# Full attention in row tiles of 32: paired maxima, two score banks, and maxima moved by DMA

## The chip, the cores and the metric

The kernel runs on one core of a Trainium2 chip. The metric is the time of one execution on the device in microseconds (us), as the median of several runs. A profile is one execution taken by the hardware profiler; its engines are TensorE (PE, with its weight loads as PEld), VectorE (DVE), ScalarE (ACT), GpSimd (POOL) and SyncE (SP, which here only issues DMAs).

## What is computed

The input is 16 sequences of 512 tokens with 128 features. Six stages follow one another, each with a layer norm ahead and a residual: a mixture of experts (8 experts, 2 per token), an attention over a window of 32 keys, the first mixture again, a second mixture of experts, a full attention, and the second mixture again. The change is in the full attention:

```python
zn = (z - mu) / sqrt(var + 1e-5) * ln_w + ln_b
qkv = (zn @ W_qkv + b_qkv).reshape(b, n, 3, H, DH)       # H = 16 heads of DH = 8
scores = einsum('bhqd,bhkd->bhqk', q, k) * scale
attn = softmax(scores, axis=-1)                          # over all 512 keys
msa = einsum('bhqk,bhkd->bhqd', attn, v)
out = z + msa.transpose(0, 2, 1, 3).reshape(b, n, d) @ W_proj + b_proj
```

## The kernel before, in words

**Order.** Each engine has its own program, written out by hand, and they meet by semaphores. Every engine runs its own instructions strictly in that order. The functions `attention(a)` hold the two attentions; `a == 1`, `full`, is the one that matters. All its loops run over steps `t` (a sequence each) and 16 positions `p` in a step. The 16 heads are four groups of four heads (`HG = 4`); position p is group p // 4 and block of 128 tokens p % 4.

**Splitting.** Queries and keys are kept in half precision as a high and a low part. A head's 8 dimensions become 24 rows (`QR`): high x high, high x low, low x high. Four heads fill 96 rows (`QROWS`). `q3` holds the queries of a group so, all four heads one above the other. The keys stand in `kz` strips, one per head, 96 rows high, with the 24 rows of that head filled and the others zero. Rows 96 to 99 of `q3` hold the four heads' negative row maxima, and `kz` has a one in the row of its head, so that the score matmul (100 rows) gives scores less their maximum.

**A position on TensorE** (the loop at the end of the PE program). For each head `part` 0 to 3: `maxima` (line 626) for the position eight ahead, then `scores` (line 647). Then `values` (lines 678) of the position before, four heads in four column tiles of the array, and then `hook`, which has a small piece of other work for nearly every p: p 0 turns the normed input, 1 the router's positions, 2 the values' projection, 3, 6, 10, 14 turn an output, 4, 8, 12 (`max_rows`, line 502 through `turn`) turn the maxima of a group, 5 turns the attention's output, 7 projects it, 9 and 11 project queries and keys, 13 and 15 serve the router. `middle` does `max_rows` of group 1 at position 3, between its heads 0 and 2. All hooks of the full attention write one PSUM bank, `TB`, and `take` waits until its last reader is done.

**PSUM.** Three banks for maxima (`MX0`, `NMX`), three for scores in the full attention (`SC0`, `NSC`), one for values, one `TB`. A maxima matmul waits for the reduction three before it, a score matmul for the exponential three before it.

**VectorE** reduces each maxima bank to one column (line 1383): two heads, then its own hook for the position before, then two heads, then `late`. **ScalarE** starts a position with the copies that belong to the hook of the position before (after hook 0, 4, 8, 12 and 13 two copies; after 2, 5, 9, 11 one; after the others none, or the router's small exponential), then does four exponentials (line 926). Its `max_rows` writes the turned maxima, negated, into rows 96 to 99 of `q3`. **SP** stores the projected parts to DRAM and loads them back as strips for the next sequence; it also fetches expert outputs.

Of the kernel before, what the change touches and what calls it, by code (L numbers as in the profile page):

```python
# [24 lines left out]
QROWS = HG * QR  # L25
VC = 16
# [21 lines left out]
MX0, SC0, PVB, TB = 0, 3, 6, 7  # L48
TB2 = 5
NMX, NSC = 3, [2, 3]  # L50
# [5 lines left out]
def build(nc, x, Wq, bq, Wk, bk, Wv, bv, Wo, bo, rw0, w1, w3, w2, lnw, lnb, Wqkv, bqkv, Wproj, bproj,  # L56
# [17 lines left out]
    with ctx:  # L74
# [16 lines left out]
        kzf = w0[:].bitcast(F16).rearrange("p (r j t) -> p r j t", r=KR, j=HG)  # L91
# [67 lines left out]
        mxs = sb("mxs", [P, 2, NT, QROWS + NH])  # L159
        rec = sb("rec", [P, NT, HG])  # L160
# [101 lines left out]
        s_mr = sem("neg_max_rows_ready")  # L262
        s_sc = sem("scores_in_psum")
# [30 lines left out]
        def maxes(a, m, p):  # L294
            return (m * POS + p) * 2 if a == 0 else SEQS * POS * 2 + (m * POS + p) * HG
# [35 lines left out]
        def strip(a, n, h):  # L331
            return (kzf if a else kzw)[:, (n * NG + h // HG) % KR, h % HG]
# [5 lines left out]
        def _(sp):  # L338
# [75 lines left out]
            def attention(a):  # L414
                kz = kzf if a else kzw
# [11 lines left out]
                def q_strips(n):  # L427
# [4 lines left out]
                    for j in range(HG):  # L432
                        sp.dma_start(q3[QR * j:QR * (j + 1), n % 2], src[j]).then_inc(s_q3, 16)

                def k_strips(n, half):
# [8 lines left out]
                    at = (n * NG + half * HALF) % KR  # L444
                    for j in range(HG):
                        sp.dma_start(kz[QR * j:QR * (j + 1), at:at + HALF, j],
                                     src[j][:, half * HALF:(half + 1) * HALF]).then_inc(s_k3[half], 16)
# [9 lines left out]
                for t in range(-4, SEQS):  # L457
# [34 lines left out]
        def _(pe):  # L492
# [114 lines left out]
            def attention(a):  # L607
# [8 lines left out]
                def maxima(m, p, part):  # L616
# [4 lines left out]
                    r, u = slice(0, QROWS), maxes(a, m, p) + part  # L621
                    if u >= NMX:
# [8 lines left out]
                    for i in range(2):  # L631
# [3 lines left out]
                                 strip(a, m, p)[r, b * P - WIN + lo:(b + 1) * P], start=False, stop=i == 1)  # L635
                    ins.then_inc(s_ms, 1)

                def scores(s, p, part):
                    if p % HG == 0 and part == 0:
                        pe.wait_ge(s_mr, group(a, s, p // HG))  # L640
# [3 lines left out]
                    o = PS[:, SC0 + u % NSC[a]]  # L644
                    if full:
                        g, kt = p // NT, p % NT
                        mm(o, strip(a, s, g * HG + part)[r, kt * P:(kt + 1) * P], q3[r, s % 2, g], start=True, stop=True)\  # L647
                            .then_inc(s_sc, 1)
                        return
                    g = p // HG  # L650
                    if part == 0:
                        mm(o, identb[:], maskd[:].unsqueeze(1).broadcast_to([P, NT, P]), start=True, stop=False)
                        for b in range(NT):
                            c = slice(b * P, (b + 1) * P)
                            ins = mm(o[:, c], strip(a, s, p)[r, c], q3[r, s % 2, g, c], start=False, stop=b == NT - 1)  # L655
                    else:
                        o = o[:, 0:(NT - 1) * WIN]
                        mm(o, identb[:], maskp[:].unsqueeze(1).broadcast_to([P, NT - 1, WIN]), start=True, stop=False)
                        for b in range(1, NT):
                            for j in range(HG):  # L660
                                ins = mm(o[ST * j:ST * (j + 1), (b - 1) * WIN:b * WIN],
                                         strip(a, s, g * HG + j)[r, b * P - WIN:b * P],
# [47 lines left out]
                def max_rows(m, g):  # L710
                    take(TB, s_mr, group(a, m, g))
                    pe.wait_ge(s_mx, maxes(a, m, (g + 1) * HG))
                    for k in range(NT):
                        ins = turn(PS[0:QROWS + HG, TB], mxs[:, m % 2, k, g * HG:g * HG + QROWS + HG], P, ident[:], k * P)
# [26 lines left out]
                def middle(t, p):  # L741
                    if p == 3 and valid(t):
# [79 lines left out]
        def _(eng):  # L822
# [23 lines left out]
            def routers(f):  # L846
                for i in range(SEQS + 1):
# [9 lines left out]
                    if i >= 8 and i - 8 < KR and f % 2 == 0:  # L857
                        kz = kzf if f else kzw
                        if f == 0:
                            eng.wait_ge(s_con, ALL_CONSTS)  # L860
                        ins = copy(kz[:, i - 8], kpat[:].unsqueeze(2).broadcast_to([P, HG, kz.shape[3]]))
                        if i - 8 == KR - 1:
# [655 lines left out]
```

## Time and profile before

| what | value |
|---|---|
| median of 3 runs | 3360.81 us (3353.99 to 3362.09) |
| time of the profiled execution | 3352.22 us |
| its span, first to last instruction | 3350.1 us |
| TensorE, VectorE, ScalarE, GpSimd busy | 78%, 53%, 44%, 49% of the span |
| mean granted clock of TensorE, as a share of 2.4 GHz | 0.913 |

The profiled execution is 2.1 us longer than its span, and 8.6 us below the median of the runs. Busy shares are means over stages with different limits: expert layers, where TensorE multiplies weights, routers, where the other engines work, and the two attentions. A matmul's row gives its duration to the end of its result, but the next one can start earlier.

### The profile page before, as it was taken

Reading aid. Unit: us, or ns where it says so; the run is one execution under the profiler, and the core shown is the slowest. Engines: PE = TensorE matmul, PEld = TensorE weight load, DVE = VectorE, ACT = ScalarE, POOL = GpSimd, SP = SyncE. Lnnn points to the kernel's source line nnn. Section 1 sums busy time; section 2 is a strip of 40 time slices with the busy share of each in tenths; the row PEclk is TensorE's granted clock in tenths of the full one; section 3 lists DMA queues with packets and bytes.
Section 4 is the critical chain, followed back from the end, with each engine's and each line's share of the span. In section 5 each row is a group of like instructions: output and inputs, shape, how many; then the busy total and the mean of one; then the engine's idle time right before and its main releaser. Section 6 shows DMA issues by size and latency. Waiting matters only on the chain.

```text
span 3350.1 us, 70350 instructions
## 1 busy us (share of the span) xinstructions
PE 2598.4 (78%) x22942; PEld 1681.8 (50%) x22942; DVE 1766.4 (53%) x5466; ACT 1478.0 (44%) x3114; POOL 1640.8 (49%) x1870
## 2 busy tenths in 40 slices
PE   2229867888888859952279969999999999959991
PEld 1226655666666646632268843333333333328881
DVE  3433325655555433346522238888888887732224
ACT  1213323444444423321234526666766666634450
POOL 5755554565654345557745562544535342134551
PEclk9999988999999979975589979999999999979996
DMA  8122222222221133222222221111111111012225
GB/s 157 45 62 75 77 81 78 67 69 68 67 70 53 33 87 102 78 81 87 63 75 72 75 76 44 39 50 38 51 43 43 51 32 38 18 31 69 74 74 162
DMA packets 264271, 222.58 MB, mean 66 GB/s; under 512 B 66278, under 2 KB 244460, under 8 KB 263404
## 3 DMA queue, kind: packets, MB, share of 16 engines
q1 hardware_dynamic: 229372, 146.98, 16.5%
q0 software_dynamic: 34560, 71.11, 6.6%
q8 instruction: 209, 3.42, 0.4%
q14 instruction: 130, 1.06, 0.1%
HBM read 114.00 MB, written 107.53 MB: 66 GB/s over the span
## 4 chain that ended last, share of the span: by engine, by line
PE 59%; another core or an unknown queue 10%; DVE 10%; issue 8%; ACT 5%; DMA 3%; SPq 3%; POOL 2%; ACTq 0%; POOLq 0%; DVEq 0%
PE PS L498 11%; PE PS L589 10%; PE PS L502 7%; PE PS L678 7%; PE PS L647 5%; PE PS L626 5%; ACT arena L826 2%; PE PS L696 2%; PE PS L630 2%; DVE mxs L1383 2%; DVE xr L1183 2%; PE PS L634 2%; PE PS L524 2%; PE PS L655 1%
## 5 line engine op out<-in xcount | busy, mean ns | idle before, releaser
L926 ACT ACTIVATE arena<-PS 128x512 f32<-128x512 f32 (+1 forms) x1344 | 699.6, 586 | 345.2 <-PE PS L647 149.6
L1069 POOL DMA_INDIRECT slot_inputs<-xs,slots x512 | 508.9, 994 | 667.0 <-DVE slots L1250 505.3
L1076 POOL DMA_INDIRECT choice_outputs<-arena x568 | 545.4, 960 | 521.3 <-DVE arena L1355 237.9
L1383 DVE TENSOR_REDUCE mxs<-PS 128x1 f32<-128x512 f32 x1024 | 653.1, 684 | 156.3 <-PE PS L626 137.5
L626 PE MATMUL PS<-w,q 96*128 96x512 f16 x1024 | 395.9, 388 | 25.3 <-DVE mxs L1383 20.9
L647 PE MATMUL PS<-q,w 100*128 100x512 f16 x1024 | 389.6, 383 | 18.7 <-ACT arena L926 18.4
L1386 DVE TENSOR_REDUCE mxs<-PS 128x2 f32<-128x320 f32 x512 | 245.0, 489 | 262.4 <-PE PS L634 193.9
L826 ACT ACTIVATE arena<-PS 128x256 f16<-128x256 f32 (+2 forms) x586 | 256.0, 448 | 223.7 <-PE PS L502 114.7
L884 ACT ACTIVATE arena<-PS,b1c 128x256 f32<-128x256 f32 x568 | 223.1, 476 | 257.5 <-PE PS L589 244.0
L1340 DVE TENSOR_TENSOR arena<-PS,arena 128x256 f16<-128x256 f32 x284 | 120.0, 422 | 403.9 <-issue 200.6
L589 PE MATMUL PS<-W,arena 128*128 x2272 | 292.1, 282 | 6.4 <-ACT arena L884 6.0
L502 PE MATMUL PS<-ident,arena 128*128 128x128 f32 x1084 | 201.4, 288 | 106.6 <-DMA arena<-slot_inputs 83.2
L589 PEld LDWEIGHTS PS<-W,arena 128*128 128x128 f32 x2272 | 266.4, 193 | 25.2 <-issue 10.0
L678 PE MATMUL PS<-arena 128*16 128x512 f32 x2048 | 270.3, 599 | 0.0
L1348 DVE SCALAR_TENSOR_TENSOR arena<-PS,arena 128x512 f32<-128x512 f32 x142 | 98.2, 691 | 315.0 <-ACT arena L879 232.1
L498 PE MATMUL PS<-arena,w 128*128 128x256 f16 x1704 | 245.7, 282 | 7.0 <-DVE arena L1340 5.4
L498 PE MATMUL PS<-arena,W 128*128 128x256 f16 x1704 | 231.1, 280 | 2.5 <-DVE arena L1340 2.3
L502 PEld LDWEIGHTS PS<-ident,arena 128*128 128x128 f32 x1084 | 122.1, 145 | 190.1 <-DMA arena<-slot_inputs 86.3
L502 PE MATMUL PS<-ident,xs 128*128 128x128 f32 x256 | 56.7, 361 | 206.1 <-DVE xs L1207 174.5
L498 PEld LDWEIGHTS PS<-arena,w 128*128 x1704 | 164.6, 97 | 72.3 <-issue 14.1
L1132 POOL TENSOR_TENSOR rs<-ve,mhalf 128x8 f32<-128x8 f32 x32 | 53.6, 1674 | 289.8 <-DVEq L1414 289.8
L498 PEld LDWEIGHTS PS<-arena,W 128*128 x1704 | 165.6, 97 | 54.6 <-issue 6.3
(180 smaller groups left out, 4075.5 us busy)
## 6 DMA issues: line engine op xcount, KB each, us to landing
arena<-slot_inputs SPq DMA_DIRECT2D x284, 129.0 KB
G<-choice_outputs SPq DMA_DIRECT2D x128, 256.0 KB
qk_parts<-qk SPq DMA_DIRECT2D x64, 256.0 KB, 2.2
q<-qk_parts SPq DMA_DIRECT2D x128, 96.0 KB
choice_outputs<-arena POOLq DMA_INDIRECT x568
slot_inputs<-xs,slots POOLq DMA_INDIRECT x512
qk_parts<-qk SPq DMA_DIRECT2D x64, 128.0 KB, 2.1
W<-qk_parts SPq DMA_DIRECT2D x128, 48.0 KB
```

Source lines behind the costliest of these rows:

```text
L498: ins = mm(o, weights(i), moving(j), start=first and k == 0, stop=last and k == 2, **kw)
L502: return nc.tensor.transpose(ps[:, at:at + width], src, ident_)
L589: ins = mm(PS[:, YB + b % 2, j * D:(j + 1) * D], h[:, at:at + P], V[:, bass.ds(off[b] + c * P, P)], start=c == 0, stop=c == C - 1)
L626: mm(PS[:, MX0 + u % NMX], q3[r, m % 2, g, qt * P:(qt + 1) * P], strip(a, m, g * HG + part)[r], start=True, stop=True).then_inc(s_ms, 1)
L647: mm(o, strip(a, s, g * HG + part)[r, kt * P:(kt + 1) * P], q3[r, s % 2, g], start=True, stop=True)\
L678: ins = mm(PS[ST * j:ST * j + VC, PVB], vt[:, s % 2, kt, g * HG + j], pT[:, (u + j) % PTR], start=kt == 0, stop=kt == NT - 1, tile_positio ...
L826: return activate(o, i, ACT.Copy, scale=scale)
L926: activate(pT[:, u % PTR, 0:n], PS[:, SC0 + u % NSC[a], 0:n], ACT.Exp, scale=SCALE).then_inc(s_pe, 1)
L1069: g.indirect_dma_start(Xs, bass.IndirectOffsetOnAxis(ap=slots[:, s, c, k:k + 1], axis=0), xs[:, n % XSR, c, k], None).then_inc(s_scat[c][n ...
L1076: g.indirect_dma_start(Yt, bass.IndirectOffsetOnAxis(ap=xid[:, b % XRING, j, D:D + 1], axis=0), yb[:, b % YRING, j], None).then_inc(s_ysc[ ...
L1383: vec.tensor_reduce(mxs[:, m % 2, p % NT, QROWS + col:QROWS + col + 1], PS[:, MX0 + u % NMX], AX, ALU.max)\
L1386: vec.tensor_reduce(mxs[:, m % 2, 2 * part:2 * part + 2, QROWS + p], PS[:, MX0 + u % NMX, 0:2 * KB].rearrange("p (b k) -> p b k", k=KB), A ...
```

## The change

In the full attention the four heads of a group stand in four groups of 32 rows: 24 rows of queries or keys, one row for the maximum (row 24 of each) and seven unused. The maxima matmul works on 24 rows, the score matmul on 25, each with a tile position, and head order is turned by two for the maxima (`other`), so that neighbouring matmuls use different row groups. Keys need no zeroed strips any more: `k3` holds them as `q3` holds the queries.

The maxima of two heads go to two neighbouring banks and one instruction reduces both. Four banks serve maxima now (two pairs), and two serve scores.

The turned maxima come out on rows 0, 32, 64 and 96, but are needed on rows 24, 56, 88 and 120. ScalarE copies 97 rows to a new tile `nm`, and SP moves four rows of it into `q3` by a DMA; the first score of a group waits for that DMA instead of ScalarE. `max_rows` of group 1 goes from position 3 to position 2.

```diff
-MX0, SC0, PVB, TB = 0, 3, 6, 7
+MX0, SC0, PVB, TB = 0, [3, 4], 6, 7
-NMX, NSC = 3, [2, 3]
+NMX, NSC = 3, [2, 2]
...
+        k3 = w0[:].bitcast(F16)[:, 0:2 * NG * T].rearrange("p (r g t) -> p r g t", r=2, g=NG)
+        mxa = mxs[:].rearrange("p a b c -> p (a b c)")[:, 0:2 * NG * (MROWS + NT)].rearrange("p (m g c) -> p m g c", m=2, g=NG)
+        nm = sb("nm", [P, 2, T], F16)
...
+        def other(part):
+            return (part + HG // 2) % HG
+
+        def moved(s, g):
+            return 16 * (s * NG // 2 + g // 2 + 1)
...
(SP, k_strips)
-                    if half == 1 and n >= 1:
+                    if half == 1 and n >= 1 and not a:
                         sp.wait_ge(s_sc, exps(a, n - 1, HALF * HG))
(SP, new, and where it is called in a step)
+                def max_rows(m, g):
+                    sp.wait_ge(s_mr, group(a, m, g))
+                    sp.dma_start(q3[QR:P:ST, m % 2, g], nm[0:MROWS:ST, g % 2]).then_inc(s_mw[g % 2], 16)
...
                         k_strips(t + 1, 1)
+                    if a and valid(t):
+                        for g in range(1, NG):
+                            max_rows(t, g)
                     if valid(t + 2):
                         parts(t + 2, 0, s_ql, s_qw, [s_q3])
                         parts(t + 2, 1, s_kl, s_kw, s_k3)
+                    if a and valid(t + 1):
+                        max_rows(t + 1, 0)
(PE, maxima)
+                    r, u = slice(0, QROWS), maxes(a, m, p) + (part // 2 if full else part)
+                    row = ST * other(part)
+                    if full and part % 2 == 0 and u >= 2:
+                        pe.wait_ge(s_mx, u - 1)
...
-                        mm(PS[:, MX0 + u % NMX], q3[r, m % 2, g, qt * P:(qt + 1) * P], strip(a, m, g * HG + part)[r],
-                           start=True, stop=True).then_inc(s_ms, 1)
+                        r = slice(row, row + QR)
+                        ins = mm(PS[:, MX0 + u % 2 * 2 + part % 2], q3[r, m % 2, g, qt * P:(qt + 1) * P], k3[r, m % 2, g],
+                                 start=True, stop=True, tile_position=(row, 0))
+                        if part % 2:
+                            ins.then_inc(s_ms, 1)
(PE, scores)
-                        pe.wait_ge(s_mr, group(a, s, p // HG))
+                        if full:
+                            pe.wait_ge(s_mw[p // HG % 2], moved(s, p // HG))
...
                     if u >= NSC[a]:
                         pe.wait_ge(s_pe, u - NSC[a] + 1)
-                    o = PS[:, SC0 + u % NSC[a]]
+                    o = PS[:, SC0[a] + u % NSC[a]]
...
-                        mm(o, strip(a, s, g * HG + part)[r, kt * P:(kt + 1) * P], q3[r, s % 2, g], start=True, stop=True)\
-                            .then_inc(s_sc, 1)
+                        r = slice(ST * part, ST * part + QR + 1)
+                        mm(o, k3[r, s % 2, g, kt * P:(kt + 1) * P], q3[r, s % 2, g], start=True, stop=True,
+                           tile_position=(ST * part, 0)).then_inc(s_sc, 1)
(PE, middle; ScalarE the same)
-                    if p == 3 and valid(t):
+                    if p == (2 if full else 3) and valid(t):
                         max_rows(t, 1)
(ScalarE, max_rows)
+                    if full:
+                        if m * NG + g >= 2:
+                            eng.wait_ge(s_mw[g % 2], moved(m, g) - 16)
+                        copy(nm[0:MROWS, g % 2], PS[0:MROWS, TB], -1.0).then_inc(s_mr, 1)
(ScalarE, ones ahead of the stage: six fills of kz become two of k3)
+                    if f == 2 and 0 <= i - 8 < 2:
+                        ins = copy(k3[:, i - 8], ones16[:, 0:NG].unsqueeze(2).broadcast_to([P, NG, T]))
(VectorE, maxima)
-                        col = p // NT * HG + part
-                        vec.tensor_reduce(mxs[:, m % 2, p % NT, QROWS + col:QROWS + col + 1], PS[:, MX0 + u % NMX], AX, ALU.max)\
+                        col, at = ST * other(2 * part) + p % NT, MX0 + u % 2 * 2
+                        vec.tensor_reduce(mxa[:, m % 2, p // NT, col:col + ST + 1:ST], PS[:, at:at + 2], AX, ALU.max)\
                            .then_inc(s_mx, 1)
```

The pitch of the strips' loads becomes 32 rows instead of 24, with as many DMAs and bytes as before. VectorE's loop calls `maxima` twice per position, once ahead of its hook and once behind, each for two heads.

## Rows read from the trace of the kernel before

**Rows 1.** The page, first line: the span and the number of instructions.
```profile
span 3350.1 us, 70350 instructions
```

**Rows 2.** Busy time by stretch: length, engines (instructions), granted clock, DMA share, GB/s.
```profile
core 0: us, PE busy (x) PEld busy (x) DVE busy (x) ACT busy (x) POOL busy (x), PEclk, DMA share, GB/s
2100.00:2800.00 700.00, 666.48 (x4252) 257.70 (x4248) 592.13 (x1429) 482.88 (x939) 318.20 (x402) 1.00 0.15 44
```

**Rows 3.** Line 1383: ns min/median/max, first and last start.
```profile
L1383 DVE TENSOR_REDUCE mxs<-PS x1024: 679/681/693, 1999.9 to 2950.1; 128x1 f32<-128x512 f32 x171
```

**Rows 4.** Groups of lines from 2100 to 2800 us: count, busy us, mean ns, idle before.
```profile
L1383 DVE TENSOR_REDUCE mxs<-PS 128x1 f32<-128x512 f32 x752 | 480.8, 684 | 101.5 <-PE PS L626 96.1
L926 ACT ACTIVATE arena<-PS 128x512 f32<-128x512 f32 x752 | 390.9, 605 | 105.0 <-PE PS L647 104.2
L647 PE MATMUL PS<-q,w 100*128 100x512 f16 x752 | 285.8, 380 | 11.2 <-ACT arena L926 11.2
```

**Rows 5.** Timeline of PE, positions 8 and 9 of a sequence: start us, length us.
```profile
2403.27 0.38 PE L626 MATMUL PS<-w,q 96*128 96x512 f16 x1
2403.49 0.38 PE L647 MATMUL PS<-q,w 100*128 100x512 f16 x1
...
2404.80 0.38 PE L647 MATMUL PS<-q,w 100*128 100x512 f16 x1
2405.11 1.05 PE L678 MATMUL PS<-arena 128*16 128x512 f32 x8
2406.09 0.64 PE L502 MATMUL PS<-ident,mxs 128*100 128x128 f32 x4
2406.57 0.38 PE L626 MATMUL PS<-w,q 96*128 96x512 f16 x1
...
2408.52 0.39 PE L647 MATMUL PS<-q,w 100*128 100x512 f16 x1 [0.26 <-ACT arena L926]
2408.84 1.05 PE L678 MATMUL PS<-arena 128*16 128x512 f32 x8
```

**Rows 6.** Timeline of ACT, position 9 of the same sequence.
```profile
2406.77 0.59 ACT L826 ACTIVATE q<-PS 4x512 f16<-4x512 f32 x1 [0.80 <-PE PS L502]
2407.38 0.60 ACT L826 ACTIVATE arena<-PS 128x512 f32<-128x512 f32 x1
2407.88 2.06 ACT L926 ACTIVATE arena<-PS 128x512 f32<-128x512 f32 x4
```

**Rows 7.** Timeline of PE, position 1 of the next sequence.
```profile
2435.70 0.38 PE L626 MATMUL PS<-w,q 96*128 96x512 f16 x1
...
2437.80 0.39 PE L626 MATMUL PS<-w,q 96*128 96x512 f16 x1 [0.62 <-DVE mxs L1383]
```

**Rows 8.** Timeline of PE, positions 2 to 4 of that sequence.
```profile
2439.69 0.38 PE L626 MATMUL PS<-w,q 96*128 96x512 f16 x1
...
2443.41 0.38 PE L626 MATMUL PS<-w,q 96*128 96x512 f16 x1
...
2444.07 0.38 PE L647 MATMUL PS<-q,w 100*128 100x512 f16 x1
2445.77 0.64 PE L502 MATMUL PS<-ident,mxs 128*100 128x128 f32 x4 [1.32 <-issue]
...
2448.69 0.38 PE L626 MATMUL PS<-w,q 96*128 96x512 f16 x1
```

**Rows 9.** Timeline of ACT, position 3 of that sequence.
```profile
2445.12 0.60 ACT L826 ACTIVATE arena<-PS 128x512 f32<-128x512 f32 x1 [2.73 <-remote]
```

**Rows 10.** Timeline of DVE, position 2 of that sequence.
```profile
2441.31 0.19 DVE L1245 TENSOR_TENSOR posr<-PS,posr 128x40 f32<-128x40 f32 x1
```

**Rows 11.** The page, group of the windowed attention's maxima, two blocks each.
```profile
L1386 DVE TENSOR_REDUCE mxs<-PS 128x2 f32<-128x320 f32 x512 | 245.0, 489 | 262.4 <-PE PS L634 193.9
```

**Rows 12.** Busy time by stretch, as rows 2: windowed attention twice, full attention once.
```profile
914.40:917.80 3.40, 1.93 (x42) 1.13 (x41) 1.80 (x11) 0.60 (x1) 2.78 (x4) 1.00 0.12 39
917.80:921.20 3.40, 2.99 (x24) 1.41 (x25) 0.20 (x1) 0.70 (x2) 3.40 (x6) 0.50 0.08 24
...
2143.70:2147.10 3.40, 2.15 (x24) 1.20 (x20) 2.24 (x9) 0.68 (x3) 2.78 (x3) 1.00 0.13 41
```

**Rows 13.** DMA issues from 2100 to 2800 us: count, KB each, median us to landing.
```profile
qk_parts<-qk SPq DMA_DIRECT2D x24, 128.0 KB, 2.1
```

More of the change, by code:

```diff
@@ L620, in maxima @@
                         pe.wait_ge(s_k3[2 * p // POS], 64 * nth(a, m))
-                    r, u = slice(0, QROWS), maxes(a, m, p) + part
-                    if u >= NMX:
+                    r, u = slice(0, QROWS), maxes(a, m, p) + (part // 2 if full else part)
+                    row = ST * other(part)
+                    if full and part % 2 == 0 and u >= 2:
+                        pe.wait_ge(s_mx, u - 1)
+                    if not full and u >= NMX:
                         pe.wait_ge(s_mx, u - NMX + 1)
@@ L634, in maxima @@
                         ins = mm(o[:, i * KB + lo:(i + 1) * KB], q3[r, m % 2, p // HG, b * P:(b + 1) * P],
-                                 strip(a, m, p)[r, b * P - WIN + lo:(b + 1) * P], start=False, stop=i == 1)
+                                 strip(m, p)[r, b * P - WIN + lo:(b + 1) * P], start=False, stop=i == 1)
                     ins.then_inc(s_ms, 1)
@@ L654, in scores @@
                             c = slice(b * P, (b + 1) * P)
-                            ins = mm(o[:, c], strip(a, s, p)[r, c], q3[r, s % 2, g, c], start=False, stop=b == NT - 1)
+                            ins = mm(o[:, c], strip(s, p)[r, c], q3[r, s % 2, g, c], start=False, stop=b == NT - 1)
                     else:
@@ L856, in routers @@
                         copy(big[i - 2][1][:, 0], stage[:, i - 2], WS).then_inc(s_hs, 1)
[L857 to L861, printed above, removed]
+                    if f == 0 and 0 <= i - 8 < KR:
+                        eng.wait_ge(s_con, ALL_CONSTS)
+                        ins = copy(kzw[:, i - 8], kpat[:].unsqueeze(2).broadcast_to([P, HG, T]))
                         if i - 8 == KR - 1:
+                            ins.then_inc(s_kz, 1)
+                    if f == 2 and 0 <= i - 8 < 2:
+                        ins = copy(k3[:, i - 8], ones16[:, 0:NG].unsqueeze(2).broadcast_to([P, NG, T]))
+                        if i - 8 == 1:
                             ins.then_inc(s_kz, 1)
@@ L935, in max_rows @@
                     eng.wait_ge(s_mt, group(a, m, g))
-                    copy(q3[QROWS:QROWS + HG, m % 2, g], PS[QROWS:QROWS + HG, TB], -1.0).then_inc(s_mr, 1)
+                    if full:
+                        if m * NG + g >= 2:
+                            eng.wait_ge(s_mw[g % 2], moved(m, g) - 16)
+                        copy(nm[0:MROWS, g % 2], PS[0:MROWS, TB], -1.0).then_inc(s_mr, 1)
+                    else:
+                        copy(q3[QROWS:QROWS + HG, m % 2, g], PS[QROWS:QROWS + HG, TB], -1.0).then_inc(s_mr, 1)
                 def values_in(n):
@@ L987, in attention @@
                                 probs(t, p, part)
-                                if p == 3 and part == (1 if full else 0):
+                                if p == (2 if full else 3) and part == (1 if full else 0):
                                     max_rows(t, 1)
@@ L1469, in attention @@
                         if valid(ahead(t, p)[0]):
-                            for part in range(HG // 2 if full else 1):
-                                maxima(*ahead(t, p), part)
+                            maxima(*ahead(t, p), 0)
                         hook(t if p else t - 1, (p - 1) % POS)
                         if valid(ahead(t, p)[0]):
-                            for part in range(HG // 2 if full else 1, HG if full else 2):
-                                maxima(*ahead(t, p), part)
+                            maxima(*ahead(t, p), 1)
                         late(t if p else t - 1, (p - 1) % POS)
```

29 lines of the change are left out of this document (18 added, 11 removed).

## The prediction

> **What bounds the kernel now.** First I read the page's span line and the stretches: 3350.1 us, of which the full attention takes some 950, with TensorE 95% busy, VectorE 85%, ScalarE 69% and the clock at its upper level of 2.4 GHz [rows 1, 2]. The maxima of its 16 sequences start between 1999.9 and 2950.1 us [rows 3], so a sequence takes 59.4 us and each of its 16 positions 3.71 us. Then the groups of lines: 752 maxima reductions use 480.8 us of VectorE, 752 exponentials 390.9 us of ScalarE, and a score matmul lasts 380 ns [rows 4]; starts are 0.218 us apart, so its result comes late but the next one doesn't.
>
> A busy share of 95% suggests that TensorE is the bound. The timelines show what ends a position. I write H for the start of its first maxima matmul, M0 to M3 and S0 to S3 for its maxima and score matmuls, e0 to e3 for the exponentials.
>
> A position with no copy on ScalarE before e0: H at 2403.27, S3 at 2404.80 (seven spacings of 0.218), the values' matmuls at 2405.11, 1.84 us after H; the hook at 2406.09 and the next H at 2406.57 [rows 5]. Only TensorE sets this one.
>
> In the next position two copies stand before e0 on ScalarE: 2406.77, 2407.38, e0 at 2407.88 [rows 6], 1.31 us after H. S3 needs the bank that e0 frees (three score banks: S3 waits for e0, S0 to S2 for exponentials of the position before). It starts at 2408.52, "<-ACT", and the values at 2408.84, 2.27 us after H [rows 5]. So the bound is a chain: hook, copy, exponential, last score, values, hook. Everything on TensorE stands in one order: values and hook are queued behind S3.
>
> **The change, part by part.**
>
> *Two score banks.* S2 now waits for e0 and S3 for e1. Four exponentials take 2.06 us, so they start 0.48 apart ((2.06-0.61)/3) and each is done 0.60 after its start [rows 4, 6]. S3 used to start 0.64 after e0's start (2408.52-2407.88); now it is 0.48 more: e0+1.12, and the values follow 0.32 later as before (2408.84-2408.52), at e0+1.44. What is queued behind that wait: M3 behind S2, and the values and the hook behind S3; ScalarE and VectorE wait for the hook.
>
> *Row tiles.* Eight matmuls of 0.218 take 1.74 us per position. Four in four groups of 32 rows can run side by side; no row shows tiles of this size in row groups, but the values' four column tiles do so: eight records in 1.05 us [rows 5]. Bounds: fully serial, S0 stays 0.22 after H; fully parallel, S0 starts about 0.03 after H. I take parallel, since that row is the nearest. It frees about 1.3 us of TensorE per position, but this is then time spent waiting for e0 and e1. It brings e0 forward by 0.19 where no copy stands before it, and nothing elsewhere.
>
> *Changing the shape of the array.* The values' second half streams from about 2405.55 for 0.43 us (as long as its first half), and the hook starts at 2406.09: about 0.1 us is lost at a change of tiling. Hook to M0 is a new change of that kind: 0.1 us per position, taken between 0 and 0.2, hidden where a copy follows the hook, since the copy starts off the hook's last matmul.
>
> *Paired maxima.* 320 elements take 489 ns [rows 11], 512 take 684 [rows 4]: 1.016 ns an element, so 1024 take 684+520 = 1204 and free the engine after 480.8/752+0.52 = 1.16 us, against 1.28 for two. That is 0.12 x 512 = 61 us off VectorE, which is not the bound and gets longer idle: priced at 0, covered by the chain above. If that cover went (a chain below 3.0 us per position), VectorE would be next.
>
> *Max rows by way of SP.* The copy of 97 rows costs what the copy of 4 rows does, 0.59 us [rows 6]. Then a DMA of 4 KB goes from SP. The nearest landing is 2.1 us [rows 13], with an issue ahead of it of some 0.4; group 1's copy is at position 2 and its first score two positions on, over 5 us later. Priced at 0; if the cover is gone, what is late is S0 of four positions per sequence. On SP it is queued behind twelve strip issues at the start of the sequence, and the stores of the projections, the next fetch and the next strips behind it. The strips are needed eight positions later, so 0. Four fewer ones-fills on ScalarE before the stage, where ScalarE is not the bound: 0. The removed wait of the second k strips: 0, they were early.
>
> *max_rows(t,1) moved from position 3 to 2.* At position 3 TensorE stood still before the four transposes (2444.07 to 2445.77 [rows 8]) because the bank TB was held by the values' copy, itself only started at 2445.12 after an idle of 2.73 us [rows 9]. That position took 2448.69-2443.41 = 5.28 us, position 2 3.72 [rows 8]. At position 2 TB is held by the router's positions until VectorE's L1245, which follows the first reductions: in the old trace 1.62 after H (2441.31-2439.69 [rows 8, 10]), with a pair 0.5+1.16 = 1.66, done at 1.85. Then transposes (0.5), tiling change, S2 and S3 at once: S3 at about 2.6, values 2.9, against 1.83. Position 2 gets 1.1 + 0.1 longer. Position 3 loses its inner stop; its copy starts about 0.2 after H if nothing holds it, e0 0.7, values 2.15, and 1.5 more for values and hook: 3.65, which is 1.6 less. What held that copy is marked "remote", by no engine of the program. It falls off the chain, or comes again 1.3 us long. I take -0.4 for both positions; bounds -0.4 and +0.9.
>
> **Sum per sequence.** By the hooks in the code:
> - positions 0, 4, 7, 8, 11, 15, no copy: values at 0.45+1.44 = 1.89 instead of 1.84, plus 0.1 tiling: 6 x 0.15 = 0.9.
> - positions 6, 10, 12, one copy: e0 at 0.2+0.5 = 0.7, values at 2.14 instead of 1.84: 3 x 0.3 = 0.9.
> - positions 5, 9, 13, 14, two copies: 2.75 instead of 2.27: 4 x 0.48 = 1.9.
> - position 1, two copies, but M3 waited for VectorE there until 2437.80, 2.10 after H [rows 7]: 0.
> - positions 2 and 3: -0.4.
>
> Together +3.3 us in 59.4. Times 16 is +53; the last two sequences have no projections (two one-copy positions fewer: -1), and eight positions before the first sequence have maxima alone (0.12 less each: -1). So +51: the profiled execution's 3352.2 becomes 3403. The three runs shown have a median of 3360.8, so on that footing 3412, which I forecast. Bounds: no tiling cost where it is charged (-10) is 3402; serial tiles (0.19 x 6 x 16 = +18), 0.2 of tiling cost (+10) and "remote" again (+21) are 3461.
>
> **The clock, a price of its own.** In the windowed attention the clock fell to 1.2 GHz for 917.8 to 921.2 after TensorE was busy 1.93 us of 3.40; in the full attention it stayed at 2.4 GHz after 2.15 of 3.40 [rows 12]. The changed position leaves TensorE waiting before S2 and S3, and its row tiles use a quarter of the rows; whether that lets the clock fall, the trace can't tell. The Trainium skill, page "TensorE: Matmul & The Clock Gate", section "Part 1: The HAM clock gate", says the throttled clock is the default and activity releases it, which speaks against this change; the trace agrees in direction [rows 12]. By it alone the third rival below would be the forecast.
>
> **Rivals.**
> - *TensorE was the bound, and is relieved (faster).* Its place is the no-copy position, where nothing but TensorE is on the chain [rows 5]. If S3 could start early enough, 1.3 us would go per position until VectorE binds: (592.1/700) x 59.4 = 50.2 us, less 32 x 0.12 = 46.4 per sequence; 16 x 13 = 208 less: about 3150. It decides if ScalarE's exponentials run ahead of TensorE, that is if e1 is done well before 1.5 us after H; by the steps above it is done at 1.53 to 2.39 [rows 4, 6]. Chance 0.10. The Trainium skill's same page, section "Part 3: Packing small matmuls", gives four row tiles a speedup of 3.07: by it 1.74 us becomes 0.57, an estimate with the same end. The trace shows no row tiles of this size.
> - *The waits shift but cancel.* No tiling cost, position 3's gain kept at 1.6, and one-copy positions already late by more than a copy: +0 to +1 per sequence, about 3365. Against it: e1 is S3's only release, and copies are late by one copy, not more [rows 5, 6]. Chance 0.13.
> - *The clock drops for much of the stage.* Values 0.98 us and hook 0.5 double: +1.5 us in a position. In a third of 256 positions +128: about 3540; in all, +380. Chance 0.12.
> - *The max rows land late.* It needs over 3 us more than the landing shown [rows 13]; each us is 64 us in all, about 3475. Chance 0.04.
>
> **How the numbers follow.** Forecast 0.61, own range 3380 to 3470. Faster is the first rival and a sliver of the second (0.12), same is most of the second, with the forecast's low edge (0.13), slower the rest (0.75); 0.3% is about what a measurement of this kernel tells from no change. The range leaves out the first rival and the clock's far end: 3352 to 3520.
>
> **What would show it.** Right: the stage's sequences about 62.7 us apart; TensorE's share well under 95% with its score matmuls released by ScalarE's exponentials in nearly every position; S3 0.55 after e1's start; VectorE 512 reductions of about 1.2 us and a share near 75%; position 3 near 3.7 and position 2 near 4.9. Wrong: score matmuls that wait for VectorE or for a DMA, a granted clock under 0.95, or positions below 3.5 us.

## The result, and the profile after

| what | before | after |
|---|---|---|
| median | 3356.42 us (3350.26 to 3362.09, 10 runs) | 3618.86 us (3601.55 to 3654.33, 10 runs) |
| ratio after / before, 95% interval | | 1.0791 [1.0759, 1.0823] |
| time of the profiled execution | 3352.22 us | 3604.95 us |
| its mean granted clock | 0.913 | 0.828 |

Slower by 7.9%, where 3412 us (1.5%) was forecast, with 3520 as the far end. The sign was right, and the size was not.

The page's first lines, and its line of the clock (40 equal slices; the full attention is slices 23 to 36):

```profile
span 3602.9 us, 69945 instructions
...
PEclk9999979999999799655998687776677777658996
```

The span is 252.8 us longer than [rows 1]. The stretch that answers to [rows 2], and the line that answers to [rows 3]:

```profile
2100.00:2800.00 700.00, 587.29 (x3288) 175.15 (x3286) 444.54 (x824) 385.58 (x730) 249.21 (x313) 0.73 0.11 34
```

```profile
L1424 DVE TENSOR_REDUCE mxs<-PS x512: 1216/1226/1230, 1999.4 to 3185.4; 128x2 f32<-128x1024 f32 x171
```

The maxima start over 1186.0 us, where they took 950.2 [rows 3], so nearly all the loss lies in the full attention. All engines are idler than before; no other engine became the bound. TensorE is still busy 84% of the stretch, but its granted clock is 0.73, where it was 1.00. The groups of the same 700 us, which answer to [rows 4]:

```profile
L1424 DVE TENSOR_REDUCE mxs<-PS 128x2 f32<-128x1024 f32 x291 | 355.9, 1224 | 250.6 <-PE PS L650 247.2 <-issue 1.4
...
L677 PE MATMUL PS<-q,w 25*128 25x512 f16 x584 | 198.3, 480 | 99.6 <-ACT arena L962 82.6 <-issue 7.8
...
L677 PEld LDWEIGHTS PS<-q,w 25*128 25x128 f16 x584 | 41.4, 95 | 234.9 <-ACT arena L962 223.9 <-issue 11.0
```

VectorE's line 1424 now waits 247.2 us for maxima, and the scores' weight loads wait 223.9 us for exponentials: the other engines wait for TensorE's serial chain, and the chain waits for them. A score matmul lasts 480 ns on the mean, where it was 380: it is a mixture of 0.38 us, at the upper level of the clock, and 0.60 us, at the lower. The timeline shows both. PE in positions 12 (its end), 13 and 14 of a sequence (start, length):

```profile
2361.67 0.39 PE L677 MATMUL PS<-q,w 25*128 25x512 f16 x1
2361.99 1.05 PE L708 MATMUL PS<-arena 128*16 128x512 f32 x8
2362.97 0.68 PE L522 MATMUL PS<-ident,mxs 128*97 128x128 f32 x4
2363.58 0.39 PE L650 MATMUL PS<-w,q 24*128 24x512 f16 x1
...
2365.32 0.39 PE L677 MATMUL PS<-q,w 25*128 25x512 f16 x1 [1.13 <-ACT arena L962]
...
2365.80 0.38 PE L677 MATMUL PS<-q,w 25*128 25x512 f16 x1
2366.12 1.17 PE L708 MATMUL PS<-arena 128*16 128x512 f32 x8
2367.22 1.12 PE L522 MATMUL PS<-ident,xs 128*128 128x128 f32 x4
2368.27 0.60 PE L650 MATMUL PS<-w,q 24*128 24x512 f16 x1
...
2370.03 0.60 PE L677 MATMUL PS<-q,w 25*128 25x512 f16 x1 [0.73 <-ACT arena L962]
...
2370.52 0.60 PE L677 MATMUL PS<-q,w 25*128 25x512 f16 x1
2371.05 1.91 PE L708 MATMUL PS<-arena 128*16 128x512 f32 x8
2372.89 1.05 PE L522 MATMUL PS<-ident,arena 128*128 128x128 f32 x4
2373.87 0.39 PE L650 MATMUL PS<-w,q 24*128 24x512 f16 x1
```

At the upper level, from the last score (2361.67) to the next H (2363.58) is 1.91 us. At the lower, from 2370.52 to 2373.87, it is 3.35: the values start 0.53 after the last score instead of 0.32, the hook 1.84 after the values instead of 0.98, and the next H 0.98 after the hook instead of 0.61. That is 1.44 us in one position, all on the chain (the hooks of 12 and 14 are both four turns of a block). The clock by the same positions (12, 13, 14):

```profile
2359.90:2363.60 3.70, 2.96 (x25) 0.91 (x25) 2.96 (x3) 2.65 (x5) 1.64 (x2) 1.00 0.12 42
2363.60:2368.20 4.60, 3.37 (x21) 1.12 (x20) 2.45 (x2) 3.13 (x6) 0.00 (x0) 0.86 0.54 170
2368.20:2373.80 5.60, 4.87 (x21) 1.20 (x20) 2.45 (x2) 3.18 (x6) 0.00 (x0) 0.51 0.00 0
```

It falls from 2.4 to 1.2 GHz in the values of position 13 (1.17 us long instead of 1.05), after row tiles and a wait of 1.13 us, and is back at 2373.87. Position 14, almost wholly at the lower level, shows TensorE busy 87% of its time: a share of busy time can't tell that it ran at half speed.

### The profile page after: what moved, and what is told of

It is laid out like the page before. It is cut to its first block, busy times and chain, and to the rows that moved or that the text cites. A ratio compares the mean times of both kernels' runs of the same rounds, so it can differ in the third digit from the quotient of the medians.

```text
span 3602.9 us, 69945 instructions
## 1 busy us (share of the span) xinstructions
PE 2708.4 (75%) x22942; PEld 1633.7 (45%) x22942; DVE 1739.2 (48%) x4954; ACT 1487.8 (41%) x3110; POOL 1640.9 (46%) x1870
## 4 chain that ended last, share of the span: by engine, by line
PE 59%; ACT 10%; another core or an unknown queue 8%; DVE 8%; issue 8%; DMA 3%; SPq 3%; POOL 2%; ACTq 0%; POOLq 0%; DVEq 0%
PE PS L518 12%; PE PS L609 10%; PE PS L708 9%; PE PS L522 9%; ACT arena L962 6%; PE PS L677 4%; ACT arena L860 2%; PE PS L726 2%; PE PS L650 2%; PE PS L656 2%; DVE xr L1224 2%; PE PS L660 2%; PE PS L544 2%; PE PS L685 1%
## 5 line engine op out<-in xcount | busy, mean ns | idle before, releaser
L962 ACT ACTIVATE arena<-PS 128x512 f32<-128x512 f32 (+1 forms) x1344 | 720.6, 580 | 448.8 <-PE PS L677 263.1
L1424 DVE TENSOR_REDUCE mxs<-PS 128x2 f32<-128x1024 f32 x512 | 624.8, 1223 | 419.4 <-PE PS L650 414.6
L677 PE MATMUL PS<-q,w 25*128 25x512 f16 x1024 | 350.1, 482 | 172.9 <-ACT arena L962 145.0
L708 PE MATMUL PS<-arena 128*16 128x512 f32 x2048 | 366.7, 797 | 0.0
L650 PE MATMUL PS<-w,q 24*128 24x512 f16 x1024 | 316.4, 488 | 11.7 <-DVE mxs L1424 7.5
L522 PE MATMUL PS<-ident,arena 128*128 128x128 f32 x1084 | 222.3, 313 | 109.5 <-DMA arena<-slot_inputs 83.5
L677 PEld LDWEIGHTS PS<-q,w 25*128 25x128 f16 x1024 | 73.0, 95 | 411.9 <-ACT arena L962 389.3
L522 PEld LDWEIGHTS PS<-ident,arena 128*128 128x128 f32 x1084 | 135.5, 158 | 227.8 <-issue 130.1
```

Of the source, the lines that this page charges most:

```text
L522: return nc.tensor.transpose(ps[:, at:at + width], src, ident_)
L650: ins = mm(PS[:, MX0 + u % 2 * 2 + part % 2], q3[r, m % 2, g, qt * P:(qt + 1) * P], k3[r, m % 2, g], start=True, stop=True, tile_position= ...
L677: mm(o, k3[r, s % 2, g, kt * P:(kt + 1) * P], q3[r, s % 2, g], start=True, stop=True, tile_position=(ST * part, 0)).then_inc(s_sc, 1)
L708: ins = mm(PS[ST * j:ST * j + VC, PVB], vt[:, s % 2, kt, g * HG + j], pT[:, (u + j) % PTR], start=kt == 0, stop=kt == NT - 1, tile_positio ...
L962: activate(pT[:, u % PTR, 0:n], PS[:, SC0[a] + u % NSC[a], 0:n], ACT.Exp, scale=SCALE).then_inc(s_pe, 1)
L1424: vec.tensor_reduce(mxa[:, m % 2, p // NT, col:col + ST + 1:ST], PS[:, at:at + 2], AX, ALU.max)\
```

## The experiments

"Chain" is the theory that the loss comes from two score banks behind TensorE's one order; "clock" is the theory that it comes from TensorE's lower level. The runs are called e1 to e11; the prediction's e0 to e3 are called the first to fourth exponential from here on. Each ratio is to the kernel before on the same chip. The kernel before had medians of 3338 to 3356 us on these chips, so rows are compared by their ratios. The clock is the granted one of 2100 to 2700 us, of the profiled execution.

| kernel | median us | ratio [95%] | clock | PE busy of 600 us |
|---|---|---|---|---|
| after | 3618.86 | 1.0791 [1.0759, 1.0823] | 0.73 | 502.83 |
| e1 paired maxima and two score banks, full rows | 3407.21 | 1.0168 [1.0138, 1.0197] | 1.00 | 561.89 |
| e2 row tiles, three score banks | 3441.54 | 1.0270 [1.0237, 1.0304] | 0.80 | 501.93 |
| e3 after, waits filled by 128-row matmuls | 3475.92 | 1.0373 [1.0272, 1.0473] | 0.95 | 537.76 |
| e9 after, waits filled by 24-row matmuls | 3588.61 | 1.0752 [1.0731, 1.0774] | 0.73 | 538.45 |
| e5 after, router's slots first | 3587.92 | 1.0693 [1.0671, 1.0714] | 0.74 | 508.05 |
| e4 after, values early | 3335.68 | 0.9948 [0.9933, 0.9964] | 0.90 | 508.88 |
| e6 after, values early and slots first | 3306.74 | 0.9861 [0.9844, 0.9878] | 0.95 | 505.86 |
| e7 before, values early | 3340.51 | 0.9955 [0.9938, 0.9972] | 1.00 | 564.05 |
| e8 e1, values early | 3349.73 | 0.9984 [0.9973, 0.9994] | 1.00 | 567.08 |
| e10 e6, group 1's maxima turned at position 0 | 3300.61 | 0.9901 [0.9882, 0.9921] | 0.94 | 517.23 |
| e11 as e10, three score banks, single maxima, slots of position 2 not first | 3283.83 | 0.9839 [0.9814, 0.9865] | 0.93 | 489.73 |

**e1: the chain without row tiles.** The kernel before, with paired maxima and two score banks, its heads still 96 and 100 rows high.

```diff
-MX0, SC0, PVB, TB = 0, 3, 6, 7
+MX0, SC0, PVB, TB = 0, [3, 4], 6, 7
-NMX, NSC = 3, [2, 3]
+NMX, NSC = 3, [2, 2]
...
-                        vec.tensor_reduce(mxs[:, m % 2, p % NT, QROWS + col:QROWS + col + 1], PS[:, MX0 + u % NMX], AX, ALU.max)\
+                        vec.tensor_reduce(mxs[:, m % 2, p % NT, QROWS + col:QROWS + col + 2], PS[:, at:at + 2], AX, ALU.max)\
```

> The kernel before with paired maxima and two score banks alone: no row tiles, no DMA of the maxima, group 1's maxima turned at position 3 as before. Theory CLOCK (two score banks cost some 3 us a sequence, and the rest of the 262 us is TensorE at 1.2 GHz, because its row tiles do little in the array while it waits): the maxima and scores on 96 and 100 rows keep the clock up, granted clock of the stage 0.95 or more, 3390 to 3440 us. Theory WAITS (two banks behind one queue cost the whole 262 us, the clock only follows): 3550 to 3620 us.

Measured: 1.0168, the clock at 1.00. The reductions of its maxima, and PE and ACT in a position with two copies ahead of the first exponential:

```profile
L1387 DVE TENSOR_REDUCE mxs<-PS x512: 1212/1224/1226, 1998.8 to 3000.5; 128x2 f32<-128x1024 f32 x171
```

```profile
2412.43 0.38 PE L628 MATMUL PS<-w,q 96*128 96x512 f16 x1
...
2414.38 0.39 PE L651 MATMUL PS<-q,w 100*128 100x512 f16 x1 [0.70 <-ACT arena L930]
...
2414.87 0.39 PE L651 MATMUL PS<-q,w 100*128 100x512 f16 x1
2415.19 1.05 PE L682 MATMUL PS<-arena 128*16 128x512 f32 x8
2416.18 0.66 PE L502 MATMUL PS<-ident,ao 128*128 128x128 f32 x4
2416.67 0.38 PE L628 MATMUL PS<-w,q 96*128 96x512 f16 x1
```

```profile
2413.74 2.16 ACT L930 ACTIVATE arena<-PS 128x512 f32<-128x512 f32 x4
```

S3 starts 1.13 after the first exponential (2414.87 - 2413.74), the values 2.76 after H, and the position takes 4.24 us: the prediction had 1.12 and 2.75. The maxima start over 1001.7 us, 51.5 more than before, and the whole span is 3405.2, 55.1 more. What is left to the change's span, 197.7 us, comes with what e1 leaves out: the row tiles, the DMA of the maxima and the turn at position 2. TensorE waits in this kernel too, and its clock stays at the upper level. The 55.1 is not two banks alone: position 3 got 1.2 us shorter (4.04 for 5.26, means of the twelve middle sequences) and the other positions 4.6 longer together.

**e2: row tiles without the chain.** The changed kernel with three score banks and three single maxima banks, as before.

```diff
-MX0, SC0, PVB, TB = 0, [3, 4], 6, 7
+MX0, SC0, PVB, TB = 0, [3, 3], 6, 7
...
-NMX, NSC = 3, [2, 2]
+NMX, NSC = 3, [2, 3]
...
-                        vec.tensor_reduce(mxa[:, m % 2, p // NT, col:col + ST + 1:ST], PS[:, at:at + 2], AX, ALU.max)\
+                        vec.tensor_reduce(mxa[:, m % 2, p // NT, col:col + 1], PS[:, MX0 + u % NMX], AX, ALU.max)\
```

> The changed kernel with three score banks and three banks of single maxima as before; row tiles, DMA of the maxima and the turn at position 2 stay. Theory CLOCK: TensorE still has little to do in a position, so the clock still falls in much of the stage (0.70 to 0.90) and the kernel stays slower than before, 3400 to 3560 us. Theory WAITS: with the third score bank back the time is that of before or less, 3250 to 3370 us.

Measured: 1.0270 at a clock of 0.80. With no bank lost, the changed kernel is still slower than full rows. Where the clock is at its upper level, positions are shorter than before (median of position 8: 3.08 us against 3.30; of 13: 3.62 against 3.75), so the loss is in the others. Of the 6.7 us that a middle sequence is longer, more than half are in position 2 (7.27 on the mean for 3.72), which has the new turn. The parts do not add up: e1 costs 1.7%, e2 2.7%, and the change 7.9%, so the lost bank cost more beside the row tiles.

**e3 and e9: fill the wait.** The changed kernel with two matmuls more ahead of S2 in each position, into the bank that M3 overwrites; they compute nothing that is used. In e3 they work on 128 rows:

```diff
+                        if part == 2:
+                            for _ in range(FILL):
+                                mm(PS[:, MX0 + u % 2 * 2 + 1], ident16[:], ones2[:], start=True, stop=True)
```

> The changed kernel with two matmuls on all 128 rows put into the wait ahead of the third score, into a bank that the fourth maxima matmul overwrites; they compute nothing that is used. Theory CLOCK: granted clock of the stage 0.95 or more, a sequence of 62 to 65 us, 3390 to 3450 us. Theory WAITS: more work in the same queue, 3620 to 3750 us. If the clock stays low with the filling, 3650 us or more, and CLOCK is wrong on what holds it up.

In e9 they are row tiles of 24 rows, in the row group that M3 uses:

```diff
...
+                                mm(PS[:, MX0 + u % 2 * 2 + 1], q3[nx:nx + QR, m % 2, g, qt * P:(qt + 1) * P],
+                                   k3[nx:nx + QR, m % 2, g], start=True, stop=True, tile_position=(nx, 0))
```

> The changed kernel with two more matmuls in the wait ahead of the third score, as in the filled run, but on 24 rows in one row group instead of all 128 rows: the same columns for TensorE, less of the array, no change of tiling. They compute nothing that is used. If it is TensorE's time without any matmul that lets the clock fall: stage clock 0.92 or more and 3430 to 3480 us, as with the full rows. If it is how much of the array works: stage clock 0.72 to 0.85 and 3540 to 3620 us.

The 600 us from 2100, first after, then e3, then e9:

```profile
2100.00:2700.00 600.00, 502.83 (x2827) 149.26 (x2826) 382.89 (x706) 331.66 (x628) 215.26 (x272) 0.73 0.12 35
```

```profile
2100.00:2700.00 600.00, 537.76 (x3580) 164.82 (x3577) 443.30 (x820) 381.99 (x726) 249.77 (x315) 0.95 0.13 40
```

```profile
2100.00:2700.00 600.00, 538.45 (x3126) 165.65 (x3119) 385.43 (x706) 333.22 (x631) 216.45 (x274) 0.73 0.12 36
```

Added work made the kernel faster: the ratio fell from 1.0791 to 1.0373, some 140 us, at a clock of 0.95. The same number of matmuls in each position, as row tiles, left the clock at 0.73 for the same busy time, and its ratio's interval overlaps that of the changed kernel. So the busy time does not decide (a matmul at the lower level counts as busy for longer); what the wait is filled with does. The 128-row fill differs from the 24-row one in three things: the rows at work, that it uses the array untiled, and its place. It starts 0.30 us after M2, while the 24-row fill runs beside M2 (2404.32 and 2404.02 in e3, 2406.82 for both in e9), which left 0.24 us of wait behind it in that position. These runs don't separate the three. In e4 below the work in the wait is 128 rows high in column tiles, and the clock rose too, but its chain is also shorter.

e3 is above the band that was expected, mostly because of one position. In the middle sequences all but positions 2, 3 and 4 run wholly at the upper level, and position 8 takes 3.48 us, as it does at that level without the fill: the fill lies in a wait. Position 2 takes 7.81 on the mean, 4.1 more than before, which would be 66 us in 16 sequences. PE in one of them:

```profile
2411.20 0.38 PE L651 MATMUL PS<-w,q 24*128 24x512 f16 x1
...
2413.05 1.17 PE L523 MATMUL PS<-ident,mxs 128*97 128x128 f32 x4 [1.46 <-DVE posr L1290]
2414.15 0.60 PE L651 MATMUL PS<-w,q 24*128 24x512 f16 x1
2414.69 1.03 PE L655 MATMUL PS<-ones,ident 128*128 128x512 f16 x2
...
2416.19 1.91 PE L712 MATMUL PS<-arena 128*16 128x512 f32 x8
```

The wait for VectorE ahead of the transposes stands before the fill, which can't cover it; the clock falls there, and the transposes, the fill itself (1.03 us for two), the values and the hook go at half speed.

**e4 to e8: put work that is needed into the wait.** The values' matmuls of the position before, 128 rows high, go from behind S3 to between S1 and M2.

```diff
                                 scores(t, p, part)
+                            if part == 1 and full and p == 0 and valid(t - 1):
+                                values(t - 1, POS - 1)
+                            if part == 1 and full and p and valid(t):
+                                values(t, p - 1)
...
-                        if p >= (1 if full else HG) and valid(t):
-                            values(t, p - (1 if full else HG))
+                        if p >= HG and not full and valid(t):
+                            values(t, p - HG)
```

> The changed kernel with the values' matmuls moved ahead of the third maxima and score, so that TensorE works while the first two exponentials run. Nothing else is changed. Theory CLOCK: about 0.8 us of each position's wait is filled with work that was queued behind it; positions of 2.9 to 3.5 us while the clock is up, stage clock 0.85 or more, 3180 to 3330 us. Theory WAITS: the bank waits are as they were and only the values' 0.98 us leave the chain, 16 us a sequence: 3350 to 3400 us with the clock still at 0.7 to 0.8.

Measured: 0.9948, some 280 us less than after by the ratios, the clock 0.90. The time lies between the two bands, a little above the first, so alone it doesn't tell the clock from the waits: the edit shortens the chain and lifts the clock. Position 4 still lost time; there I had thought of the DMA of the maxima. SP's issue of that DMA, then PE, ScalarE, VectorE and GpSimd:

```profile
2312.82 0.53 SPq L462 DMA_DIRECT2D q<-nm  x1
```

```profile
2316.76 0.38 PE L650 MATMUL PS<-w,q 24*128 24x512 f16 x1
2318.19 0.37 PE L677 MATMUL PS<-q,w 25*128 25x512 f16 x1 [1.05 <-ACT arena L964]
```

```profile
2317.45 2.27 ACT L964 ACTIVATE arena<-PS 128x512 f32<-128x512 f32 x4 [1.65 <-PE PS L677]
```

```profile
2317.49 2.38 DVE L1426 TENSOR_REDUCE mxs<-PS 128x2 f32<-128x1024 f32 x2 [1.48 <-remote]
```

```profile
2311.52 1.10 POOL L1112 DMA_INDIRECT slot_inputs<-xs,slots  x1 [18.42 <-DVE slots L1293]
```

The group's first score starts 5.4 us after the issue, released by an exponential. The profile has no landing of that DMA, but in the eleven sequences from the second on that have four indirect DMAs the score starts 0.14 to 0.16 us after the end of the exponential of position 3 that frees its bank. What is late there is that exponential, not the DMA. VectorE was held there until the same moment. The exponential starts 5.87 to 6.07 us after the first of GpSimd's four indirect DMAs in each of these sequences, which returns below for position 3.

In e5 VectorE does the router's slots of position 2 ahead of the first pair, with nothing else changed:

```diff
+                        if full and p == 2:
+                            hook(t, 1)
                         if valid(ahead(t, p)[0]):
                             maxima(*ahead(t, p), 0)
-                        hook(t if p else t - 1, (p - 1) % POS)
+                        if not (full and p == 2):
+                            hook(t if p else t - 1, (p - 1) % POS)
```

> The changed kernel, but at position 2 VectorE does the router's slots ahead of the first pair of maxima, so that the bank TB comes free about 1.2 us sooner for the turn of group 1's maxima. Theory CLOCK: the stop of position 2 (third maxima matmul 3.1 us after the first) shortens to about 2 us and its dip in the clock becomes rarer, 1.5 to 3 us a sequence, 3560 to 3600 us; the clock elsewhere stays low (0.70 to 0.80). If the turn at position 2 is what brings the clock down: stage clock over 0.9 and 3450 us or less.

Measured: 1.0693. In the changed kernel position 2 stops before the transposes, with the clock at its lower level:

```profile
2386.71 0.60 PE L650 MATMUL PS<-w,q 24*128 24x512 f16 x1
...
2388.78 1.17 PE L522 MATMUL PS<-ident,mxs 128*97 128x128 f32 x4 [1.45 <-DVE posr L1286]
2389.88 0.60 PE L650 MATMUL PS<-w,q 24*128 24x512 f16 x1
```

M2 is 3.17 us behind M0 there, 3.08 in the median of the sequences; in e5 it is 1.65. That wait was real, and ending it was worth some 1%. e6 has both edits, e4's and e5's:

> The values' matmuls early, as in the run of that name, and the router's slots first at position 2. Theory CLOCK: position 2 loses 1.0 us of its stop, and with the turn sooner the moved maxima land before position 4's first score, which waited 1.5 us for them: 2.5 us a sequence and a few dips of the clock less, 3260 to 3310 us, clearly under the kernel before. If the position 4 wait is not for the DMA: 3310 to 3330 us.

Measured: 0.9861, the clock 0.95. The reductions start over 895.6 us instead of 1186.0, and less than the 950.2 before:

```profile
L1426 DVE TENSOR_REDUCE mxs<-PS x512: 1212/1225/1229, 2001.6 to 2897.2; 128x2 f32<-128x1024 f32 x171
```

e7 and e8 put e4's order into the kernel before and into e1, to see what the order is worth with full rows:

> The kernel before with the values' matmuls ahead of its third maxima and score: shows what the order alone is worth without row tiles. TensorE has 1.74 us of maxima and scores, 0.98 of values and a hook of 0.5 to 0.9 in a position and is the bound at the upper clock. Expected: the waits of the two-copy positions go (0.4 us in five of them), 3310 to 3345 us, clock 0.98 or more in the stage.

> Paired maxima and two score banks on full rows, with the values' matmuls early. Expected: the wait for two banks (some 3.5 us a sequence in the run without the early values) is filled by the values, so that TensorE's own work is the bound again: 3310 to 3360 us, stage clock 0.98 or more. If two banks cost something that no reordering fills: 3380 us or more.

Measured: 0.9955 and 0.9984, both at a clock of 1.00. Both lie in their bands. With full rows the order gains 0.45%, and it pays back the lost bank of e1 (1.0168 to 0.9984) with little left. With row tiles it takes the ratio from 1.0791 to 0.9948. In these runs row tiles paid only in an order that shortens their waits.

**e10 and e11: a better version.** e10 is e6 with `max_rows` of group 1 at position 0 instead of 2 (and VectorE's hook first there too); e11 has besides three score banks and single maxima, as e2, and at position 2 VectorE's first maxima are ahead of its hook again.

```diff
-                    if p == (2 if full else 3) and valid(t):
+                    if p == (0 if full else 3) and valid(t):
                         max_rows(t, 1)
```

> The version with early values and slots first, with group 1's maxima turned at position 0 (VectorE takes the router's logits first there, too). The stop of position 2 and the 0.7 us that position 4's first score waited for the moved maxima should both go, 2 us a sequence, and the clock's dips at positions 2 to 5 with them: 3255 to 3290 us. If position 4 still waits: the wait was not the DMA's, 3290 to 3310 us.

> The same with three score banks and three banks of single maxima. If the values in the wait make the third bank needless, the single reductions (0.12 us more per pair on VectorE, which is near its bound at 50 us a sequence) make it slower than its sibling with pairs by 10 to 50 us: 3270 to 3330 us. If the third bank still matters: 3200 to 3250 us.

Measured: 0.9901 and 0.9839. e10 missed its first band and lies in its second, that of a wait that is not the DMA's; by ratio it is worse than e6. e11's time lies in the band of a needless third bank, but it is not slower than e10, as that band had it. It has the lowest ratio, though its interval and e6's overlap: the two can't be told apart. Both intervals lie under 1, but within 2% of it. Their stretches still lie under the upper level; e11's:

```profile
2100.00:2700.00 600.00, 489.73 (x3934) 168.49 (x3930) 546.57 (x1323) 452.87 (x868) 297.42 (x376) 0.93 0.16 48
```

VectorE is now busy 91% of the time. By that share it may be the next bound, as the first rival had it; no run tests that.

## Why the prediction was wrong, point by point

**The step that failed is "The clock, a price of its own".** It said that the trace couldn't tell whether the changed position lets the clock fall, left the clock out of the sum, and gave it a chance of 0.12. A second term failed with it, "-0.4" for positions 2 and 3, of which more below.

In the twelve middle sequences (the third to the fourteenth) a sequence took 77.1 us instead of 60.1. e3 tells what of these 17.0 us is the clock: outside positions 2 and 3 its clock stays up nearly throughout, and its positions then last as long as the changed kernel's at that level (3.48 us at 8, 3.84 at 11 in both). There a sequence is 51.1 us before, 53.8 in e3 and 64.1 in the changed kernel: 2.7 for everything else, where 3.7 was forecast, and 10.3 for the clock, some 165 us in 16 sequences. Positions 2 and 3 took 4.0 more, partly by the clock too. The changed kernel has both kinds in one place: position 11 took 3.84 us in the five sequences where the clock stayed up, and 5.98 in the seven where it was down.

The rival's price was about right (+1.5 us in a position; 1.44 by the rows above, 2.14 in position 11). Its extent was not: "a third of 256 positions" gave 3540, and a granted clock of 0.73 means that 54% of the stage ran at the lower level. The prediction named the waits and the quarter of the rows, but the only rows that it weighed were the granted clock of before against busy shares [rows 12]. The two stretches there also differ in what the matmuls were: the windowed attention's are small tiles (128 x 16 and 32 x 16). The table of the experiments shows that the busy share doesn't order the clock: e11 has 0.93 with the least busy time, e9 0.73 with 49 us more. What exactly in the row tiles lets the clock fall stays open (e3 and e9 above).

**Two score banks: right in the step.** S3 starts 1.14 after the first exponential in the changed kernel (median; 1.12 forecast), and the positions with two copies took 0.49 us longer in e1 (5, 9 and 13 alike; 0.48 forecast). That the sum of +51 is near e1's 55.1 is in part luck: the sum has a cost of tiling and a turn at position 2 that e1 lacks, and e1's total holds the 1.2 us that position 3 lost. The sign "S3 0.55 after e1's start" was a slip: 1.12 less 0.48 is 0.64, and 0.65 was measured.

**Row tiles: right on speed.** The first four matmuls of a position start within 0.01 us of each other, and M2 0.23 after M0 at the upper level, where four took 0.87 before. The Trainium skill, page "TensorE: Matmul & The Clock Gate", section "Part 3: Packing small matmuls", gives four row tiles 3.07 times the speed; the trace agrees that they run side by side (0.87/0.23 is 3.8, by starts, which is not the same measure). The end that the first rival drew from it, 3150 us, didn't come: the second exponential of a position was done 1.5 to 2.2 us after H at the upper level, where the rival needed well before 1.5, and the clock fell. With other work in the wait e6 went part of that way.

**Changing the shape of the array: right.** From S3 to the next H takes 1.91 us at the upper level in position 8, where it took 1.77 (2406.57 - 2404.80 [rows 5]): 0.14 for the changes, and the position's +0.18 (3.48 for 3.30) stands against the +0.15 forecast. So "positions below 3.5 us" was no sign of being wrong: the forecast itself has 3.45 there.

**Paired maxima: right.** 1224 ns measured, 1204 forecast. VectorE was busy 77% of the 600 us in e1 (463.32/600; about 75% was forecast), and 64% of the longer stage of the changed kernel (444.54/700).

**Max rows by way of SP: right.** In the changed kernel the first score of each position of the middle sequences, those that need the DMA among them, starts within 0.01 us of H; e4's suspicion of it fell.

**Position 2 and 3: wrong in size.** The term was -0.4 us in a sequence with +0.9 as its bound, and +4.0 was measured, some 64 us in all. The place of the new wait was right (TB, held until VectorE's router work), but position 2 took 7.18 us on the mean, where 4.9 was forecast: the wait was longer, and the transposes, the values and the hook went at half speed. Position 3 took 5.81, where 3.65 was forecast and 5.28 was the row: its copy on ScalarE came 1.15 us after H where 0.2 was forecast if nothing held it, the bound that the prediction kept as "remote". The start of H, the copy, and the first and last of GpSimd's indirect DMAs of that sequence:

```profile
2394.09 0.43 PE L650 MATMUL PS<-w,q 24*128 24x512 f16 x1
```

```profile
2395.24 0.60 ACT L860 ACTIVATE arena<-PS 128x512 f32<-128x512 f32 x1 [3.62 <-PE PS L764]
```

```profile
2389.53 1.10 POOL L1110 DMA_INDIRECT slot_inputs<-xs,slots  x1 [27.91 <-DVE slots L1291]
...
2393.49 0.96 POOL L1110 DMA_INDIRECT slot_inputs<-xs,slots  x1 [0.30 <-issue]
```

The traces tie the late copy to those DMAs in time. In the stage's first sequence, which has none, the copy starts 0.04 us after its matmuls, before and after the change. In e5, in the eleven sequences with four of them, it starts 5.83 to 5.88 us after the first one, whether its matmuls had been done for 0.92 us or for 2.00. In e1, where the copy comes 1.35 us after the first one, it is hardly held, and position 3 took 4.04. By what means they hold ScalarE no run shows.

## What to carry to other kernels

Where a change makes TensorE's matmuls shorter, or use fewer rows, and it then waits for another engine, price the lower clock before forecasting a gain. Here everything serial on TensorE nearly doubled at the lower level, and the busy share hid it. Where there is needed work on 128 rows, try it in the wait before taking rows away: the same row tiles went from 1.0791 to 0.9861 by the order of the work alone. And read the granted clock stretch by stretch beside the busy share, before and after.

## What was unexpected of the hardware

With equal busy time (537.76 and 538.45 of 600 us), TensorE's granted clock was 0.95 when the added matmuls worked on 128 rows of the untiled array, and 0.73 when they worked on 24 rows beside M2. In this kernel extra matmuls that nobody reads took some 140 us off the time. And the clock fell in a kernel with TensorE busy 84% of the stage by the profile, and in e9 with 90%, while e1 kept it at 1.00 with 94% and e3 at 0.95 with 90%. Last, ScalarE's late copy of position 3 keeps time with GpSimd's indirect DMAs, which it does not wait for in the program: in e5 it starts 5.83 to 5.88 us after the first of them.
